# Layer-norm stage: weights loaded in 32 pieces as tiles of x arrive, quantised x stored from ACT's queue

### What does this kernel compute?

```python
def reference(x, ...):
    xn = _layernorm(x, axis=-1)
    return x + attention(xn, ...) + ffn(xn, w_gate, w_up, w_down)

def _layernorm(x, axis=-1, eps=1e-5):
    m = jnp.mean(x, axis=axis, keepdims=True)
    v = jnp.var(x, axis=axis, keepdims=True)
    return (x - m) / jnp.sqrt(v + eps)

# attention: x is xn, [4, 4096, 1024]; 16 heads of 64, window 128
qkv = x @ qkv_w + qkv_b
local = _local_attention(heads(q), heads(k), heads(v))
pooled = x.reshape(B, nlat, chunk, D).mean(axis=2)      # 64 latent tokens
rq = x @ rq_w + rq_b                                     # 4 heads of 64
rk, rv = jnp.split(pooled @ rkv_w + rkv_b, 2, axis=-1)
remote = softmax(rq @ rk, masked) @ rv @ rout_w + rout_b
gate = jax.nn.sigmoid(local @ gl_w + remote_h @ gr_w)
out = (gate * local + (1.0 - gate) * remote_h) @ out_w + out_b

# ffn: activations in 8 bits per row, weights ternary
def _act_quant(x):
    scale = 127.0 / jnp.clip(jnp.max(jnp.abs(x), axis=-1, keepdims=True), 1e-05)
    return jnp.clip(jnp.round(x * scale), -128.0, 127.0) / scale
gate = silu(_bitlinear(x, w_gate)); up = _bitlinear(x, w_up)
return _bitlinear(gate * up, w_down)                     # inner size 4096
```

### Which lines change?

The six weight loads of POOL become 32 pieces. Piece p of the first 16 is asked for when tile p of x has landed; the others go in pairs at the head of the first eight rows of POOL's products, each pair once tile 16 + r has landed. Waits on weights count the pieces. The store of a quantised tile is no longer asked for by SP but by ACT, on ACT's own queue: after the copy of the next tile of the group, for the group's last after its own copy. ACT waits for all stores at its end of the stage.

```diff
@@ -402,11 +402,6 @@
                     e.wait_ge(xn_ready, j - NXB + 1)
             e.dma_start(out=xb[j % NXB][:, :],
                         in_=x_src(j)).then_inc(x_in[j % NXB], 16)
-            i = j - NXB - 1
-            if 0 <= i < NT:
-                e.wait_ge(xq_evac, i + 1)
-                e.dma_start(out=xq_scr[i, :, :], in_=xqt[:, i % 4, :]
-                            ).then_inc(xq_out[i % 4], 16)
             if j == 8:
                 for dst, src in [
                     (lmask_t[:, :, :], lmask[:, :, :]),
@@ -546,6 +541,13 @@
                 e.wait_ge(xq_out[i % 4], 16 * (i // 4))
             e.activation(out=xqt[:, i % 4, :], in_=pb[6 + i % 2].bitcast(F16),
                          func=AFT.Copy, bias=-H_OFF).then_inc(xq_evac, 1)
+            if i % 4 >= 1:
+                xq_store(i - 1)
+
+        def xq_store(i):
+            e.wait_ge(xq_evac, i + 1)
+            e.dma_start(out=xq_scr[i, :, :], in_=xqt[:, i % 4, :]
+                        ).then_inc(xq_out[i % 4], 16)
 
         for g, js in enumerate(GROUPS):
             m = len(js)
@@ -560,6 +562,8 @@
                 for j in GROUPS[g - 1]:
                     if is_own(j):
                         xq_copy(j - 1)
+                if is_own(GROUPS[g - 1][-1]):
+                    xq_store(GROUPS[g - 1][-1] - 1)
             e.wait_ge(rr_ready, g + 1)
             for k, j in enumerate(js):
                 if j >= 3:
@@ -584,6 +588,8 @@
                     e.activation(out=xb[j % NXB][:, :], in_=xb[j % NXB][:, :],
                                  func=AFT.Copy, scale=sq[:, b, k:k + 1],
                                  bias=C_H).then_inc(xr_ready, 1)
+        for i in range(4):
+            e.wait_ge(xq_out[i], 16 * (NT // 4))
 
     def pe_ln(e):
         e.wait_ge(ident_in, 48)
@@ -624,10 +630,10 @@
                     inst.then_inc(xqt_mm, 1)
             if g == 4:
                 e.wait_ge(x_evac, NT + 1)
-                e.wait_ge(wk_in, 16)
+                e.wait_ge(wk_in, 16 * 8)
                 qk_chunk(e, pb[0], 1024, 0, 0).then_inc(k_mm, 1)
                 qk_chunk(e, pb[1], 1024, 1, 0).then_inc(k_mm, 1)
-                e.wait_ge(wv_in, 16)
+                e.wait_ge(wv_in, 16 * 8)
                 v_chunk(e, pb[2], 0, 0).then_inc(v_mm, 1)
                 v_chunk(e, pb[3], 1, 0).then_inc(v_mm, 1)
             elif g == 5:
@@ -636,7 +642,7 @@
                 e.wait_ge(k_evac, 2)
                 qk_chunk(e, pb[1], 1024, 1, 1).then_inc(k_mm, 1)
                 e.wait_ge(xq_evac, NT)
-                e.wait_ge(wq2_in, 16)
+                e.wait_ge(wq2_in, 16 * 8)
                 qk_chunk(e, pb[6], 0, 0, 1).then_inc(q_mm, 1)
                 qk_chunk(e, pb[7], 0, 1, 1).then_inc(q_mm, 1)
             elif g == 6:
@@ -648,7 +654,7 @@
                 e.wait_ge(gd_step, 56)
                 vgate_chunk(e, pb[0], 0).then_inc(rq_mm, 1)
                 e.wait_ge(k_evac, 4)
-                e.wait_ge(wrq_in, 16)
+                e.wait_ge(wrq_in, 16 * 2)
                 rq_chunk(e, pb[1], 1)
                 vgate_chunk(e, pb[1], 1).then_inc(rq_mm, 1)
 
@@ -658,23 +664,42 @@
         e.memset(rkz[:, :, :, :], 0.0)
         e.memset(rvz[:, :, :, :], 0.0).then_inc(zero_ready, 1)
         w3 = qkv_w.rearrange("(c p) n -> p c n", p=128)
-        for c in (2, 1, 0):
-            e.dma_start(out=Wqkv[:, :, 1024 * c:1024 * c + 1024],
-                        in_=w3[:, :, 1024 * c:1024 * c + 1024]
-                        ).then_inc((wq2_in, wk_in, wv_in)[c], 16)
-        e.dma_start(out=rkvw[:, :, :], in_=rkv_w.rearrange(
-            "(c p) n -> p c n", p=128)).then_inc(wq_in, 16)
-        e.dma_start(out=Wrout[:, :, :], in_=rout_w.rearrange(
-            "(c p) n -> p c n", p=128)).then_inc(wq_in, 16)
-        e.dma_start(out=Wrq[:, :, :], in_=rq_w.rearrange(
-            "(c p) n -> p c n", p=128)).then_inc(wrq_in, 16)
-
-
+        rkv3 = rkv_w.rearrange("(c p) n -> p c n", p=128)
+        rout3 = rout_w.rearrange("(c p) n -> p c n", p=128)
+        rq3 = rq_w.rearrange("(c p) n -> p c n", p=128)
+
+        def x_landed(j):
+            e.wait_ge(x_in[j % NXB], 16 * (j // NXB + 1))
+
+        def w_piece(n):
+            if n < 24:
+                c = (2, 1, 0)[n // 8]
+                sl = slice(1024 * c, 1024 * c + 1024)
+                e.dma_start(out=Wqkv[:, n % 8, sl], in_=w3[:, n % 8, sl]
+                            ).then_inc((wq2_in, wk_in, wv_in)[c], 16)
+            elif n < 28:
+                sl = slice(2 * (n - 24), 2 * (n - 24) + 2)
+                e.dma_start(out=rkvw[:, sl, :], in_=rkv3[:, sl, :]
+                            ).then_inc(wq_in, 16)
+            elif n < 30:
+                sl = slice(4 * (n - 28), 4 * (n - 28) + 4)
+                e.dma_start(out=Wrq[:, sl, :], in_=rq3[:, sl, :]
+                            ).then_inc(wrq_in, 16)
+            else:
+                e.dma_start(out=Wrout[:, n - 30, :], in_=rout3[:, n - 30, :]
+                            ).then_inc(wq_in, 16)
+
+        for p in range(16):
+            x_landed(p)
+            w_piece(p)
         e.wait_ge(const_in, 16 * 10)
-        e.wait_ge(wv_in, 16)
+        e.wait_ge(wv_in, 16 * 8)
         n = 0
         for r in range(10):
             if r < 8:
+                x_landed(16 + r)
+                w_piece(16 + 2 * r)
+                w_piece(17 + 2 * r)
                 row, dst = Wqkv[:, r, 2048:3072], Wvg[:, r, :]
             else:
                 row, dst = (vb, routb)[r - 8][:, :], (bvg, rbg)[r - 8][:, :]
@@ -693,10 +718,10 @@
                                 in1=wtmp[:, :, w:2 * w],
                                 op=Alu.add).then_inc(gd_step, 1)
                 n += 1
-        e.wait_ge(wk_in, 16)
-        e.wait_ge(wq2_in, 16)
-        e.wait_ge(wrq_in, 16)
-        e.wait_ge(wq_in, 16 * 2)
+        e.wait_ge(wk_in, 16 * 8)
+        e.wait_ge(wq2_in, 16 * 8)
+        e.wait_ge(wrq_in, 16 * 2)
+        e.wait_ge(wq_in, 16 * 6)
```

### Where does the old version spend its time?

One profiled execution on the slowest core, in us unless ns is written; L12 is line 12 of the kernel. 1 busy time (PEld: TensorE's weight loads), 2 busy tenths in 40 slices (PEclk: granted clock), 3 DMA queues, 4 the chain that ended last, 5 costly groups with the idle time before them and its releaser, 6 DMA issues.

```text
span 1274.4 us, 23361 instructions; the slowest of 8 cores (1256.8 to 1274.4 us)
## 1 busy us (share of the span) xinstructions
PE 1080.7 (85%) x8196; PEld 599.5 (47%) x8196; DVE 686.6 (54%) x1365; ACT 589.9 (46%) x961; POOL 180.2 (14%) x165
## 2 busy tenths in 40 slices
PE   0505868888888888855989999999999999999997
PEld 0303546676666676632434444444444444444443
DVE  3566767777888777772767533423343324323321
ACT  0828547767777676454888612321232112221300
POOL 1088001121121121120000000000000000000011
PEclk9856879999999999977999999999999999999999
DMA  9997479787886876446997531222022221221074
GB/s 196 198 263 200 136 166 256 242 246 216 255 260 197 252 242 209 156 141 204 264 289 237 99 59 42 65 60 75 27 73 50 75 40 53 66 66 34 34 139 109
DMA packets 122451, 190.86 MB, mean 150 GB/s; under 512 B 74080, under 2 KB 76384, under 8 KB 122336
## 3 DMA queue, kind: packets, MB, share of 16 engines
q1 hardware_dynamic: 111216, 162.10, 45.7%
q0 software_dynamic: 11120, 27.27, 9.1%
HBM read 162.07 MB, written 20.97 MB: 144 GB/s over the span
## 4 chain that ended last, share of the span: by engine, by line
PE 68%; DVE 10%; DMA 9%; issue 5%; ACT 3%; SPq 3%; DVEq 0%; POOLq 0%; ACTq 0%; PEldq 0%; POOL 0%; PEld 0%
PE psum L1663 14%; PE psum L1665 14%; PE psum L1677 9%; PE psum L1680 9%; PE psum L303 7%; PE psum L1019 5%; PE psum L311 4%; DMA slab<-wg_l 3%; DMA xb<-x_own 3%; SPq L420 2%; DMA slab<-wu_l 2%; PE psum L901 1%; ACT slab L1531 1%; PE psum L326 1%; DVE psum L1079 1%
## 5 line engine op out<-in xcount | busy, mean ns | idle before, releaser
L1663 PE MATMUL psum<-WG,XQ 128*128 128x512 fp8e4 x1024 | 389.2, 380 | 13.0 <-DVE H L1596 12.6
L1665 PE MATMUL psum<-WU,XQ 128*128 128x512 fp8e4 x1024 | 389.1, 380 | 0.0
L1596 DVE SCALAR_TENSOR_TENSOR H<-psum,usc,sg_sb 128x512 f32<-128x512 f32 x128 | 96.0, 750 | 305.1 <-ACT sg_sb L1539 304.7
L1539 ACT ACTIVATE sg_sb<-psum,gsc 128x512 f32<-128x512 f32 x128 | 87.3, 682 | 367.9 <-PE psum L1663 367.8
L1677 PE MATMUL psum<-WD,xh 128*128 128x512 fp8e4 x512 | 194.0, 379 | 0.0
L1680 PE MATMUL psum<-WD,xh 128*128 128x512 fp8e4 x512 | 194.0, 379 | 0.0
L1663 PEld LDWEIGHTS psum<-WG,XQ 128*128 128x128 bf16 x1024 | 100.3, 98 | 139.4 <-issue 21.0
L303 PE MATMUL psum<-XN,Wqkv 128*128 128x128 bf16 x2112 | 133.6, 223 | 27.4 <-DVE lsf L1247 25.8
L1665 PEld LDWEIGHTS psum<-WU,XQ 128*128 128x128 bf16 x1024 | 100.3, 98 | 119.6 <-issue 1.1
L303 PEld LDWEIGHTS psum<-XN,Wqkv 128*128 128x128 bf16 x2112 | 124.9, 100 | 31.0 <-issue 31.0
L1601 DVE TENSOR_REDUCE hmax<-H 128x1 f32<-128x512 f32 x128 | 87.7, 685 | 13.6 <-DVE H L1596 0.5
(11 more groups left out here) (196 smaller groups left out, 1417.0 us busy)
## 6 DMA issues: line engine op xcount, KB each, us to landing
slabA<-wd_l SPq DMA_DIRECT2D x36, 512.0 KB, 6.9
slab<-wu_l SPq DMA_DIRECT2D x28, 512.0 KB, 6.6
slab<-wg_l SPq DMA_DIRECT2D x24, 512.0 KB, 7.2
slabA<-wu_l SPq DMA_DIRECT2D x23, 512.0 KB, 8.9
slabA<-wg_l SPq DMA_DIRECT2D x21, 512.0 KB, 8.0
slabB<-wd_l SPq DMA_DIRECT2D x19, 512.0 KB, 7.2
xb<-x_own SPq DMA_DIRECT2D x16, 512.0 KB, 29.1
xb<-x_other SPq DMA_DIRECT2D x16, 512.0 KB, 8.8
```

What stands on the lines that cost most here:

```text
L1539: e.activation(out=sg_sb[:, i % 2, :], in_=pb[i % 2][:, :], func=AFT.Silu, scale=gsc[:, t:t + 1]).then_inc(silu_ready, 1)
L1596: e.scalar_tensor_tensor(out=hp, in0=pb[2 + i % 2][:, :], scalar=usc[:, t:t + 1], in1=sg_sb[:, i % 2, :], op0=Alu.mult, op1=Alu.mult).then ...
L1663: gi = e.matmul(bg[:, :], XQ[:, t % 4, kk, :], WG[:, nt, kk, :], start=(kk == 0), stop=(kk == 7))
L1665: ui = e.matmul(bu[:, :], XQ[:, t % 4, kk, :], WU[:, nt, kk, :], start=(kk == 0), stop=(kk == 7))
```

### What were the times without the change?

| | before |
|---|---|
| median of 3 runs | 1270.73 us (1269.53 to 1271.72) |
| profiled execution, own time | 1276.39 us |
| its span, slowest core | 1274.4 us |
| spans of the 8 cores | 1256.8 to 1274.4 us |
| busy: PE, DVE, ACT, POOL | 1080.7, 686.6, 589.9, 180.2 us |
| DMA queues' share: q1 hardware, q0 software | 45.7%, 9.1% |

### Faster or slower?

New time over old: 0.9894, so faster.

| | before | after |
|---|---|---|
| median | 1270.55 us (1269.53 to 1271.72) | 1256.82 us (1255.75 to 1259.95) |
| ratio after / before | | 0.9894, 95% interval 0.9875 to 0.9912 |
| profiled execution, own time | 1276.39 us | 1255.77 us |
| its span, slowest core | 1274.4 us | 1253.9 us |
| mean of the 8 spans | 1265.2 us | 1248.1 us |

What follows compares the result with a forecast made beforehand. The chain of work through the layer-norm stage bounds the kernel, paced by ACT, then POOL. POOL's 70 + 67 + 14 = 151 us ends the stage near 152 instead of 166 us, 14 us saved: 1257 us, range 1245 to 1268.

Steps and rivals of the forecast that it cites:

- Tiles 9 to 12 of x come in time: Layer-norm stage, ACT before group 2: tile 12 lands near 59 us, most of the 18.54 us wait goes.
- end its part about 24 us earlier: Layer-norm stage: ACT alone, with both waits mostly gone and 5 us paid for issues, would end it about 24 us earlier.
- The stores on ACT's queue give back most of 11.1 us: Layer-norm stage: stores no longer stand behind x, so most of ACT's 11.1 us waiting for quantised-x buffers goes.
- An ACT issue costs 0.33 us: Layer-norm stage: ACT pays 16 store issues at the 0.33 us of an unblocked one, 5 us.
- the 3 us of the rival: ACT's issues take 3 us on full DMA engines, 48 us against 30 saved; kernel about 1289 us; slower 0.10.
- POOL becomes last and ends the stage: Layer-norm stage: POOL's products, after tiles 15 and 16 and weight issues, end it near 152 instead of 166 us.
- 70 + 67 + 14 = 151 us: POOL's end: start about 70 us, ten rows of products 67 us, 16 weight issues of some 0.85 us, 14 us.
- The later stages shift as they are: After the layer-norm stage: later stages keep their lengths, so its 14 us saving reaches the kernel's end.

### Why was the prediction right, and which of its terms were not?

Predicted were 1257 us, 14 us saved; measured are 1256.82 us, 13.7 us saved. The mechanism held: late tiles of x were the brake, holding the weights back removed it, and POOL then ended the stage. That the number was hit to within 1 us is partly luck, as the last point shows. The main cause is that only 12 of the 32 weight pieces, and no longer all the weights, are asked for while the first 13 tiles of x are on their way, so tile 12 is taken up at 50.32 instead of 76.59 us. With the weight pieces in step with x alone, and the stores left on SP, the kernel took 1258.36 us (ratio 0.9878); with the 32 pieces all asked for at the start it took 1272.25 us (0.9993). The ratios of these runs are to 1273.33 us, the kernel before in 19 runs made beside them. How much the kernel gets from it is set by POOL, whose ten rows of products now end the layer-norm stage: with two of them left out it took 1246.52 us (0.9809).

- **Tiles 9 to 12 of x come in time.** Right. ACT's wait ahead of that group, group 2, fell from 18.54 to 1.24 us. The last of the four was forecast to land near 59 us and was taken up at 50.32 us. The forecast kept the start of the stage as it was, and that was a miss, to the good side: POOL's first weight issue is at 8.46 us instead of 1.70 us, tiles 0 to 4 arrive with little beside them, and the first group starts at 16.73 instead of 27.47 us. The transfers of the core rose from 175 to 219 GB/s in the first 20 us. ACT, which was forecast to end its part about 24 us earlier if nothing else held it up, took up its fifth group 35.5 us earlier.
- **Why x was late at all.** With the six whole loads all asked for by 7 us, DMA was full until 100 us (share 1.03 to 1.06), and a load of this core's own x took 29.1 us in the median from issue to landing; with the weights paced it took 17.5 us. (The loads of the other half's x, which the changed kernel asks for earlier and needs later, went from 8.8 to 21.8 us.) The Trainium skill, "DMA: Bandwidth & Descriptors", section "Queues, rings and completion order", says that each DMA engine goes round the queues that have work. By that rule a second queue that is never empty keeps taking its turns whatever its loads are cut into, and the traces agree: cut and not held back, the pieces leave tile 12 at 76.44 us (76.59 before the change), held back they bring it at 50.32 us.
- **The stores on ACT's queue give back most of 11.1 us.** This is the step that failed. It counted ACT's waits for slots of quantised x that were not yet stored as time that the move of the stores would win; the final sum went by POOL and did not need it. The waits did go (11.1 us before, 1.6 us after the change), but with the stores alone moved the kernel took 1272.03 us against 1273.33 us (0.9979, interval 0.9955 to 1.0004), and the changed kernel with its stores put back on SP took 1258.36 us against 1256.82 us, which the intervals don't tell apart. Alone, the move is mostly eaten: of 11.1 us the stage ended 4.4 us earlier in the mean of the cores, as ACT takes up the late tiles 2.5 us later and its next two groups grow from 16.9 to 17.7 and 19.2 us, 0.6 us of it in each a wait for its own copy ahead of the group's last store. Why x comes later stays open. Beside the paced weights, ACT has 14.0 us of such waits with the stores on SP and can afford them, because POOL ends the stage either way (its last operation starts at 142.8 us in the mean of the cores, and at 144.0 us with the stores on SP). The same page of the Trainium skill, in its section "Rules for kernel authors", says that spreading transfers over the issuing engines brings no bandwidth and only saves issue time; the run with the stores alone agrees with that: from 60 to 100 us the core moved 246 and 264 GB/s, and 257 and 259 GB/s before.
- **An ACT issue costs 0.33 us, and not the 3 us of the rival.** Right: 326 to 345 ns each, with DMA's share above 1.0 from 20 to 120 us. In the changed kernel SP's issues beside them were short too (0.33 to 0.57 us), so the better test is the stores alone moved to ACT, with the weights asked for at the start: there ACT's four issues from 48 to 52 us took 326 to 345 ns each, while SP's at that time took 2.2 to 3.9 us. SP's queue holds many loads of 512 KB, ACT's never more than four stores. That the length of its own queue is what holds an issue up fits this, but no run varied it alone.
- **POOL becomes last and ends the stage.** Right, by the 8.5 us that DVE waits for it and by the run with two rows left out. Its terms were too high: forecast 70 + 67 + 14 = 151 us (start, ten rows of products, issues), measured 143.4. It began at 67.67 us, and the rows took about 65 us. The 14 issues between the rows took 9.0 us of POOL's time and some 2 us of gaps; a piece of 128 rows of `Wqkv` costs 0.53 us, and I had taken 0.85 us, near the 0.9 us of a load of 1024 rows.
- **The later stages shift as they are.** Not quite. In the two profiled executions the stage gives 19.5 us, 5.5 more than forecast, and the attention stage is 3.9 us longer in the mean of the cores (418.3 to 422.2 us), of which the feed-forward stage gives 1.5 us back; 17.1 us are left for the mean core. The other 3.4 us down to 13.7 need no loss in a stage: the profiled execution of the kernel before was 5.8 us above that kernel's median, and its slowest core gained 20.5 us (1274.4 to 1253.9). The interval of the ratio, 0.9875 to 0.9912, is a gain of 11 to 16 us. So the hit of 14 us is partly luck: a stage gain forecast too low, and a loss behind it that was not forecast at all.

About 1 us of the attention stage's loss can be seen: PE stands idle while POOL finishes, its granted clock is 0.50 (1.2 of 2.4 GHz) from 140 to 160 us, and from the first `pooled` to the end of `RVO` (the pooled tokens' `rv` times `rout_w`) 10.8 us pass instead of 9.8. That the clock is the reason fits, but no run shows it alone. The rest stays open. The same stage took 418.8 us with the stores alone moved, 418.6 with the weights alone, 421.1 with two rows left out and 421.2 with all pieces at the start, so it follows neither half of the change alone: it is 421 to 422 us in the three kernels that have both the 32 pieces and the stores on ACT, and 418 to 419 us in the others. Each of these is a mean over the cores of one execution, whose cores lie 7 to 16 us apart.

### What carries over to other kernels?

Where a stage starts with a bulk load that nobody needs for the first 60 us beside tiles that are needed at once, tie the bulk load's issues to the arrival of the tiles; cutting it into pieces without that did nothing here. Before crediting a wait that a change removes, look which engine becomes last: here 14.0 us of waits on ACT made no difference that could be measured once POOL ended the stage, while each row of POOL's work was worth some 5 us. When comparing stages by profiles, look first how far each profiled execution is from its kernel's median. When an in-order engine both issues the paced loads and computes, it starts computing only when its last early wait is met, so its own work belongs in the sum.

### What did the runs show of the hardware?

- Issues of ACT on its own queue took 326 to 394 ns on every core of the four kernels that had them, with the DMA engines full. With the weights asked for at the start and the stores alone moved, SP's issues of 48 to 52 us took 2.2 to 3.9 us beside ACT's of 326 to 345 ns; with the weights paced, SP's issues of `x_other` took at most 0.57 us on the slowest core.
- A weight load with conversion from float32 to bfloat16 asked for by POOL took it 0.53 us for 128 rows of 1024 numbers and 0.9 us for 1024 such rows: eight times the rows for 1.7 times the time, so splitting one load in eight costs POOL 4.2 us instead of 0.9.
